# Attention scores of two batches from stacked bf16 parts, and the value products of a batch in one burst

### What does this kernel compute?

```python
x = L0_attn_x                      # (32, 256, 128), float32
xn = layernorm(x)
h = layernorm(xn, ln1_g, ln1_b)    # inside the attention block
q, k, v = split(h @ in_proj_w.T + in_proj_b)           # 16 heads of 8
scores = q @ k.T / sqrt(8) + causal_mask(rel_pos)      # per head, 256 x 256
s = xn + softmax(scores) @ v @ out_w.T + out_b
s = s + relu(layernorm(s, ln2_g, ln2_b) @ w1.T + b1) @ w2.T + b2
g = silu(token_mix(xn, W_r, W_k, W_v, mu_r, mu_k))     # sigmoid(r) * (relu(k)^2 @ W_v)
out = x + s * g
```

### Which lines change?

For the third and fourth batch the queries and keys are split into three bf16 parts (high, middle, low). The parts go to HBM and come back as two stacks in which the six products of parts that matter stand below one another on the contraction axis: 6 x 8 = 48 rows for each head, the other 80 rows filled with zeros. One bf16 product over 128 rows then gives a score tile. `kM` is no longer built for these batches. The value products of a batch stand in one burst (steps 5, 9, 13; the last batch keeps its two halves), VectorE normalises the whole batch at once, and `prob` holds six groups instead of four. The third unit of the last two groups is turned into psS0 and psS1. Projections, parts of the token mix and the addition of the second layer norm's epsilon move to other steps or engines.

```diff
-HELD = 4
+HELD = 6
...
+        whole = sb("whole", [128, 2, 2, SEQ])
+        rest = sb("rest", [128, 2, SEQ])
+        parts = sb("parts", [128, 2, PARTS, 2, SEQ], BF16)
+        qst = sb("qst", [128, 2, HEADS, SEQ], BF16)
+        kst = sb("kst", [128, 2, HEADS, SEQ], BF16)
+        parts_dram = nc.dram_tensor("parts_dram", (2, 2, PARTS, HEAD_DIM, HEADS, SEQ), BF16).ap()
...
+        def unit_bank(g, i):
+            if i == 2 and g >= ALL_GROUPS - 2:
+                return f"psS{g - (ALL_GROUPS - 2)}"
+            return f"psB{i % 2}"
...
+            def fill_rows(n):
+                for stack in (qst, kst):
+                    shape = [TILE - STACK, HEADS * SEQ // 512, 512]
+                    sp.dma_start(stack[STACK:TILE, n].rearrange("p (a h) q -> p a (h q)", h=2),
+                                 idle[STACK:TILE].unsqueeze(1).to_broadcast(shape)).then_inc(s_stack[n], 16)
+            def store_part(n, c, made):
+                sp.wait_ge(made, n + 1)
+                for i in range(2):
+                    sp.dma_start(parts_dram[n, i, c].rearrange("d h q -> h d q"),
+                                 parts[:, n, c, i]).then_inc(s_pout[n][c], 16)
+            def load_keys(n, c):
+                sp.wait_ge(s_pout[n][c], 16 * 2)
+                part = parts_dram[n, 1, c:c + 1].rearrange("c d h q -> c d (h q)")
+                sp.dma_start(kst[stack_rows(c), n], part.to_broadcast(
+                    [PARTS - c, HEAD_DIM, HEADS * SEQ])).then_inc(s_stack[n], 16)
+            def load_queries(n, c):
+                sp.wait_ge(s_pout[n][PARTS - 1 - c], 16 * 2)
+                sp.dma_start(qst[stack_rows(c), n], parts_dram[n, 0, 0:PARTS - c].rearrange(
+                    "c d h q -> (c d) (h q)")).then_inc(s_stack[n], 16)
+            def build_stack(n):
+                store_part(n, 0, s_hi)
+                store_part(n, 1, s_mid)
+                load_keys(n, 0)
+                load_queries(n, 2)
+                store_part(n, 2, s_low)
+                load_keys(n, 1)
+                load_queries(n, 1)
+                load_keys(n, 2)
+                load_queries(n, 0)
...
             sp.dma_start(cst[:, C_MLP:C_ALL], consts[:, C_MLP:C_ALL]).then_inc(s_cmlp, 16)
+            sp.wait_ge(s_idle, 1)
+            fill_rows(0)
+            fill_rows(1)
+            build_stack(0)
+            build_stack(1)
...
+            def remains(n):        # GpSimd, steps 4 and 7
+                nc.gpsimd.tensor_tensor(rest[:], whole[:, n], parts[:, n, 0], ALU.subtract).then_inc(s_rest, 1)
+            def low(n):            # GpSimd, steps 5 and 8
+                nc.gpsimd.tensor_tensor(parts[:, n, 2], rest[:], parts[:, n, 1], ALU.subtract).then_inc(s_low, 1)
+            def high(n):           # ScalarE, steps 4 and 7
+                nc.scalar.activation(parts[:, n, 0], whole[:, n], ACT.Copy).then_inc(s_hi, 1)
+            def middle(n):         # ScalarE, steps 5 and 8
+                nc.scalar.activation(parts[:, n, 1], rest[:], ACT.Copy).then_inc(s_mid, 1)
...
+            def stacked_scores(g, n, grp):
+                for j in range(GROUP):
+                    ps = claim_scores(g, j)
+                    h = GROUP * j + grp
+                    nc.tensor.matmul(ps[:, 0:TILE], qst[:, n, h, 0:TILE], kst[:, n, h, 0:TILE], start=True, stop=True)
+                    nc.tensor.matmul(ps[:, TILE:SCORES], qst[:, n, h, TILE:SEQ], kst[:, n, h, :], start=True,
+                                     stop=True).then_inc(s_sps, 1)
             def scores(g):
                 b, grp = g // GROUPS, g % GROUPS
+                if b in STACKED:
+                    if grp == 0:
+                        pe.wait_ge(s_stack[b - 2], 16 * (2 + 2 * PARTS))
+                    stacked_scores(g, b - 2, grp)
+                    return
...
-                ps = claim(f"psB{i % 2}", (s_prob, UNITS * g + i + 1))
+                ps = claim(unit_bank(g, i), (s_prob, UNITS * g + i + 1))
...
+                if s in (5, 9, 13):
+                    weigh_values(s // GROUPS - 1, (0, 1))
+                if s == 15:
+                    weigh_values(LAST, (0,))
                 if s % 2 == 1 and s >= 3:
-                    weigh_values((s - 3) // 2)
                     turn_scores(s - TURN_LAG, 2)
...
-                if s == 4:
+                if s == 3:
+                    project_qk(2)
+                if s == 5:
                     mix_r(0)
-                if s == 5:
-                    project_qk(2)
                 if s == 6:
                     mix_y(0)
+                    project_qk(3)
...
-                if s == 9:
-                    project_qk(3)
...
+            weigh_values(LAST, (1,))
             turn_middle(LATE)
-            weigh_values(2 * LAST + 1)
             up(LATE, 0)
+            attend(LAST)
             up(LATE, 1)
-            attend(LAST)
```

More of the change, by code:

```diff
@@ L47 @@
 UNITS = 3
+STACKED = range(2, BATCHES)
+PARTS = 3
+STACK = PARTS * (PARTS + 1) // 2 * HEAD_DIM
 SQUARE = 32
@@ L145, in gated_block @@
         gate = sb("gate", [128, BATCHES, SEQ])
-        qT = sb("qT", [128, BATCHES, SEQ])
-        kT = sb("kT", [128, BATCHES, SEQ])
-        kM = sb("kM", [128, BATCHES, GROUPS, SEQ])
+        qT = sb("qT", [128, 2, SEQ])
+        kT = sb("kT", [128, 2, SEQ])
+        kM = sb("kM", [128, 2, GROUPS, SEQ])
+        whole = sb("whole", [128, 2, 2, SEQ])
[4 more added lines that the diff above has]
+        parts_dram = nc.dram_tensor("parts_dram", (2, 2, PARTS, HEAD_DIM, HEADS, SEQ), BF16).ap()
         score = sb("score", [128, 2, GROUP, SCORES])
@@ L196, in gated_block @@
         s_vps, s_v = sem("s_vps"), sem("s_v")
+        s_whole, s_hi, s_rest, s_mid, s_low = sem("s_whole"), sem("s_hi"), sem("s_rest"), sem("s_mid"), sem("s_low")
+        s_pout = [[sem(f"s_pout{b}_{c}") for c in range(PARTS)] for b in STACKED]
+        s_stack = [sem(f"s_stack{b}") for b in STACKED]
         s_dx, s_xk, s_xr = sem("s_dx"), sem("s_xk"), sem("s_xr")
@@ L242, in gated_block @@
         MIX_K_BANK = ["psP", "psP"]
-        MIX_R_BANK = ["psQ", "psB1"]
+        MIX_R_BANK = ["psB1", "psB1"]
         MIX_Y_BANK = ["psQ", "psB1"]
@@ L280, in store_half, with stack_rows @@
                 sp.dma_start(ov[b, :, t], yo[:, b % 2, t]).then_inc(s_out[b], 16)
+            def fill_rows(n):
[8 more added lines that the diff above has]
+                                 parts[:, n, c, i]).then_inc(s_pout[n][c], 16)
+            def stack_rows(c):
+                first = (0, 3, 5)[c] * HEAD_DIM
+                return slice(first, first + (PARTS - c) * HEAD_DIM)
+            def load_keys(n, c):
[17 more added lines that the diff above has]
+                load_queries(n, 0)
             load_x(0)
@@ L323, in keys_apart @@
                                         ALU.mult).then_inc(s_km, 1)
+            def remains(n):
+                pool.wait_ge(s_whole, 2 * n + 2)
+                pool.wait_ge(s_hi, n + 1)
+                if n:
+                    pool.wait_ge(s_mid, n)
+                nc.gpsimd.tensor_tensor(rest[:], whole[:, n], parts[:, n, 0], ALU.subtract).then_inc(s_rest, 1)
+            def low(n):
+                pool.wait_ge(s_mid, n + 1)
+                nc.gpsimd.tensor_tensor(parts[:, n, 2], rest[:], parts[:, n, 1], ALU.subtract).then_inc(s_low, 1)
             def differences(p):
@@ L355, in power2 @@
             def power2(b):
+                pool.wait_ge(s_mv2, b + 1)
+                nc.gpsimd.tensor_scalar(lnb[:, 0], mv2[:, :, 1], EPS, 0.0, ALU.add, ALU.add).then_inc(s_var2, 1)
                 pool.wait_ge(s_var2, b + 1)
@@ L410, in _ @@
                     norm2(s // GROUPS - 1)
+                if s == 5:
+                    low(0)
                 if s < ALL_GROUPS - 1:
@@ L423, in _ @@
                     keys_apart(1)
+                if s == 4:
+                    remains(0)
                 if s == 5:
@@ L426, in _ @@
                 if s == 6:
-                    keys_apart(2)
+                    differences(1)
                 if s == 7:
-                    differences(1)
+                    remains(1)
                 if s == 8:
+                    low(1)
                     without_down(0)
                 if s == 10:
-                    keys_apart(3)
-                if s == 11:
                     square(1)
@@ L471, in queries @@
                     act.wait_ge(s_kaps, b + 1)
-                nc.scalar.activation(qT[:, b], q_source(b), ACT.Identity, scale=QSCALE, bias=bqs[:]).then_inc(s_q, 1)
+                dst, done = (whole[:, b - 2, 0], s_whole) if b in STACKED else (qT[:, b], s_q)
+                nc.scalar.activation(dst, q_source(b), ACT.Identity, scale=QSCALE, bias=bqs[:]).then_inc(done, 1)
             def keys(b):
-                nc.scalar.activation(kT[:, b], k_source(b), ACT.Identity, bias=col(C_BK)).then_inc(s_kT, 1)
+                dst, done = (whole[:, b - 2, 1], s_whole) if b in STACKED else (kT[:, b], s_kT)
```

(88 more changed lines are left out.)

### Where does the old version spend its time?

One profiled execution on the slowest core, in us unless ns is written; L12 is line 12 of the kernel. 1 busy time (PEld: TensorE's weight loads), 2 busy tenths in 40 slices (PEclk: granted clock), 3 DMA queues, 4 the chain that ended last, 5 costly groups with the idle time before them and its releaser, 6 DMA issues.

```text
span 100.5 us, 2787 instructions; the slowest of 8 cores (99.2 to 100.5 us)
## 1 busy us (share of the span) xinstructions
PE 90.4 (90%) x933; PEld 67.3 (67%) x933; DVE 76.9 (76%) x383; ACT 65.8 (65%) x149; POOL 66.9 (67%) x93
## 2 busy tenths in 40 slices
PE   5977897979999997998999999999999996999790
PEld 2334584756777776866765896889688654687680
DVE  4475959898896849998999799995886698066261
ACT  5023874999886938568997694579572996650520
POOL 7749867799341936997797098939770968922820
PEclk9999999999999999999999999999999999999999
DMA  2988995000000000000000000000020010000011
GB/s 59 145 157 279 303 355 207 22 0 0 0 10 0 0 0 10 0 0 0 3 7 0 0 0 10 0 0 0 3 55 0 0 55 0 7 3 0 0 52 52
DMA packets 3214, 4.51 MB, mean 45 GB/s; under 512 B 256, under 2 KB 2432, under 8 KB 3200
## 3 DMA queue, kind: packets, MB, share of 16 engines
q1 hardware_dynamic: 3200, 4.34, 15.7%
HBM read 3.81 MB, written 0.52 MB: 43 GB/s over the span
## 4 chain that ended last, share of the span: by engine, by line
PE 65%; DMA 10%; ACT 8%; DVE 7%; issue 4%; SPq 3%; DVEq 0%; ACTq 0%
PE psB L880 19%; DMA relA<-in_rel_qk 10%; PE psQ L1010 10%; PE psP L1049 6%; PE psS L968 5%; PE psS L971 5%; DVE score L694 5%; ACT prob L516 3%; ACT score L508 2%; PE psS L1040 2%; SPq L268 2%; PE psP L1040 2%; PE psQ L1040 2%; PE psP L931 2%; PE psS L1064 2%
## 5 line engine op out<-in xcount | busy, mean ns | idle before, releaser
L694 DVE CUSTOM_DVE_ANT_0 score<-psS,relA 128x128 f32<-128x128 f32 (+1 forms) x128 | 36.8, 352 | 7.1 <-PE psS L971 6.1
L344 POOL TENSOR_TENSOR score<-negmax,score 128x256 f32<-128x256 f32 (+2 forms) x34 | 26.1, 789 | 19.6 <-DVE negmax L694 19.6
L516 ACT ACTIVATE prob<-psB 128x512 f32<-128x512 f32 x48 | 27.4, 598 | 11.2 <-PE psB L880 11.0
L880 PE MATMUL psB<-cst,score 128*128 128x128 f32 x192 | 28.0, 280 | 2.2 <-ACT prob L516 1.9
L880 PEld LDWEIGHTS psB<-cst,score 128*128 128x128 f32 x192 | 20.7, 141 | 10.5 <-issue 6.0
L508 ACT ACTIVATE score<-score,negmax 128x128 f32<-128x128 f32 (+1 forms) x54 | 21.0, 453 | 3.6 <-DVE negmax L694 3.6
L968 PE MATMUL psS<-kM,qT 32*128 32x128 f32 x128 | 10.8, 321 | 2.0 <-DVE score L706 0.8
L1010 PE MATMUL psQ<-prob,vst 128*32 128x256 f32 (+1 forms) x256 | 12.1, 329 | 0.0
L971 PE MATMUL psS<-kM,qT 32*128 32x256 f32 x128 | 11.2, 384 | 0.0
L968 PEld LDWEIGHTS psS<-kM,qT 32*128 32x128 f32 x128 | 6.9, 183 | 6.1 <-issue 1.8
L694 DVE DVE_READ_ACCUMULATOR2_ANT negmax<- 128x1 f32 x128 | 10.5, 82 | 0.0
(11 more groups left out here) (129 smaller groups left out, 142.8 us busy)
## 6 DMA issues: line engine op xcount, KB each, us to landing
relA<-in_rel_qk SPq DMA_DIRECT2D x4, 512.0 KB, 10.3
cst<-in_consts SPq DMA_DIRECT2D x1, 704.0 KB, 10.4
xin<-in_x SPq DMA_DIRECT2D x4, 128.0 KB, 6.5
out<-yo SPq DMA_DIRECT2D x3, 128.0 KB, 1.9
cst<-in_consts SPq DMA_DIRECT2D x1, 256.0 KB, 9.7
cst<-in_consts SPq DMA_DIRECT2D x1, 200.5 KB, 4.5
out<-yo SPq DMA_DIRECT2D x2, 64.0 KB, 1.6
```

The source lines that it names most:

```text
L344: ins = nc.gpsimd.tensor_tensor(rows, top, rows, ALU.subtract)
L516: nc.scalar.activation(prob[:, g % HELD, i], bank[f"psB{i % 2}"][:], ACT.Exp).then_inc(s_prob, 1)
L694: ins = nc.vector.tensor_tensor_reduce(out=score[:, g % 2, j, keys], in0=bank[f"psS{j}"][:, keys], in1=relA[:, n % HEADS, SEQ - (t + 1) * ...
L880: return nc.tensor.transpose(dst, src, ident)
```

### How long did it take before?

| what | before |
|---|---|
| time, median of 3 runs (lowest, highest) | 101.93 us (101.61, 104.58) |
| the profiled execution: time, span of its slowest core | 102.31 us, 100.5 us |
| TensorE busy (matmul) | 90.4 us |
| VectorE busy | 76.9 us |
| GpSimd busy | 66.9 us |
| ScalarE busy | 65.8 us |
| DMA moved | 4.51 MB |
| share of TensorE in the chain that ended last | 65% |
| granted TensorE clock, mean of the core | 1.000 |

### Faster or slower?

Slower: a run takes 4.8% more time than it did.

| what | before | after |
|---|---|---|
| time, median (lowest, highest) | 102.30 us of 4 runs (101.61, 104.58) | 107.08 us of 4 runs (106.27, 107.71) |
| ratio, 95% interval | 1 | 1.048 [1.0417, 1.0543] |
| profiled execution: time, span of its slowest core | 102.31 us, 100.5 us | 107.12 us, 105.3 us |
| spans of the eight cores | 99.2 to 100.5 us | 100.7 to 105.3 us |
| TensorE, VectorE, GpSimd, ScalarE busy | 90.4, 76.9, 66.9, 65.8 us | 90.0, 72.4, 69.7, 67.7 us |

The change made the kernel 4.8% slower. In the profiled execution core 1 is the slowest, with 105.3 us, while core 2 needs 100.7 us for the same program.

A forecast was written before the change was run, and what follows sets the result against it. TensorE was taken to set the pace from the ninth step on, VectorE close behind. Sum as written: 101.93 - 1.8 (scores) - 0.6 (projections) - 0.5 (last units) + 0.4 (ScalarE) + 0.3 (burst) = 99.3 us; range 96.6 to 102.0 us.

The forecast's parts named there:

- the zeros and the trip through HBM: Filling and moving the stacks: expected off the path if the stack lands by the ninth step, so no time counted.
- The way to slower that it named: Low part, stores and late loads in sequence: first stack 4 us late, about 103.5 us; any slower result had chance 0.14.
- the burst of values: Value products in bursts of 2.9 us, VectorE waiting before normalising: 0.3 us lost for two of the bursts.
- ScalarE's passes: Four added passes on ScalarE, 2.4 us in all, mostly in the fifth to ninth step: 0.4 us lost.
- The moved projections: Projections of two batches, 0.86 us each, leave full TensorE steps for earlier, looser ones: 0.6 us gained.
- The last units in score banks: Last units placed in score banks spare TensorE a wait behind one 0.61 us exponential: 0.5 us gained.
- The scores: Stacked score products from the ninth step on: 0.64 us a step instead of 0.86 us, 1.8 us saved over eight steps.

### Why was the prediction wrong?

The forecast was 99.3 us, 2.6% faster; measured were 107.08 us, 4.8% slower. The forecast's own terms add up to 99.7 us; the slip of 0.4 us is small beside the miss. Steps are counted from 0.

**Main cause: what building the stacks puts in front of TensorE.** The changed kernel stands at 1.048 of the time before. With the same score products on stacks that cost nothing to build (no zeros, no splits, no stores and loads, the scores reading zeros) it stood at 1.0128, each against its own runs of before, so the building is worth 3.5 of the points. Most of it on the slowest core of the profiled execution is the 2.6 MB of zeros. The last constants landed 11.3 to 14.8 us after their issue instead of 10.1 to 12.7 us, TensorE stood idle for 2.5 us in step 2, and its clock then fell to 1.2 GHz: steps 2 and 3 took 13.26 us there and 8.25 us on the core that was spared. The zeros alone, added to the kernel before, made it 2.7% slower [1.0143, 1.0404]. Issued after the constants they held up the stack instead, by up to 4.0 us (1.0341). The step of the prediction that failed was that the zeros and the trip through HBM are off the path if the stack lands by the ninth step (step 8): it asked when the stack lands, and not what the zeros do to the load in flight ahead of them. The way to slower that it named had the first stack landing 4 us late, for 103.5 us. In the changed kernel the stack was late by 1.8 us at most, on two cores; the load that cost most was another, the constants.

On order in a queue the Trainium skill ("DMA: Bandwidth & Descriptors", section "Queues, rings and completion order") says that each DMA engine takes descriptors in ring order, but that data descriptors carry no barrier, so a later one may finish before an earlier one. That allows what was seen, an earlier load landing later with others behind it in the same queue; no run here shows how the two overlap in the engines.

**Second cause: the burst of values.** The prediction put it at 0.3 us, as the same work with a wait of VectorE. With stacks that cost nothing, putting the value products back into two halves for each batch took the kernel from 1.0128 to 0.9881, 2.5 points. From step 2 to the warm-keeping products in front of the last MLP a core at the full clock took 75.28 us with the burst and 73.46 us with the halves, 1.8 us; the rest comes with one core in each execution with the burst that ended 0.8 or 1.2 us after all others. The products of the odd steps had covered TensorE's waits for ScalarE. Gathered into every fourth step they left step 4 with 0.65 us of waiting for the keys' copy, and step 8 with 1.11 us for an exponential. Step 8, which holds no value products in either order, took 5.05 us against 3.94 us, more than half of the loss. Steps 9 and 13 grew by 1.3 us each, but by products that had moved there from other steps.

**ScalarE's passes**, a part of the building, were put at 0.4 us. On a core that waits for no DMA step 8 took 6.11 us, and 5.05 us without the passes: 1.06 us. Leaving out the second split alone, with the zeros issued late, took 1.05 us from steps 7 and 8. The passes themselves were sized rightly, at 2.4 us for four (0.63 us each in the trace); what counted is that the middle part stands, with a wait for GpSimd, ahead of the copy that the MLP's products need.

**The moved projections**, put at 0.6 us gained, gained nothing that shows. Step 6 on that core grew from 4.67 to 5.54 us, the 0.86 us that came in, so it was not loose. In step 4, 0.89 us of products went out and 4.06 us stayed (4.08 us before), because ScalarE's copy held TensorE up. With free stacks and the values in halves step 4 took 3.19 us, so that gain was there and the burst hid it.

**The last units in score banks**, put at 0.5 us, gained nothing: from step 14 to the warm-keeping products it was 16.45 us before and 16.68 us after.

**The scores were right**: 0.67 us for a step against 0.86 us, forecast 0.64 us. Steps 9 to 12, all stacked and one projection lighter, took 18.86 us instead of 20.30 us. With free stacks and the values in halves the whole kernel came out 1.2% faster, which is what was left of these gains when the stacks cost nothing.

**What was left out altogether is the clock.** The sum took each wait at its length. Core 1 and core 3 waited alike for the constants, 2.5 and 2.3 us; the one whose clock fell needed 13.26 us for steps 2 and 3, the other 10.46 us. The kernel's time is that of its slowest core, so a fall on one of eight is enough. The Trainium skill ("TensorE: Matmul & The Clock Gate", Part 1) names the two states, 1.2 and 2.4 GHz, and says that "the default state is throttled, and activity releases the throttle". The trace agrees on core 1, with 0.50 in 24 to 26 us, TensorE busy for all of it, after the idle stretch; core 3 stayed at 1.00 after the same stretch.

**What stays open.** Why the clock fell on one core and not on another after like waits is not shown. How the loss divides between zeros, passes and transfers depends on what else is there. Without zeros, on 48 rows, the waits around step 8 brought the clock down on six cores of the profile, and all four executions took over 105 us, with no interval; but there the score products over 48 rows cost 0.25 us a step against 128, so that this kernel is not the changed one less its zeros. With neither zeros nor burst, on 48 rows too, it still stood at 1.0108 [0.999, 1.0225], and with nothing to build and no burst at 0.9881. The kernels with free stacks compute two batches on zeros; whether that changes their time by itself was not tried.

### What carries over to other kernels?

Bytes that nobody waits for are not free while a load that somebody waits for is in flight on the same DMA engines; issue them when no such load is left, and ask then who waits for them in turn. Leaving them out is not free either, if TensorE's products then run over fewer rows than their neighbours. On a full engine, work that waits for nobody is also what covers its waits on others, so before gathering it into one burst, look in the timeline at which waits it stood behind. A gap on TensorE is to be priced with the clock that may follow it, on the slowest of all cores.

### What did the runs show of the hardware?

- The same 2.0 us without a product, from 20 to 22 us, after which TensorE had work again, was followed by a granted clock of 0.50 on core 1 of the changed kernel (22 to 28 us) and by 1.00 on core 3. On core 7 it fell to 0.50 (30 to 32 us) behind waits of 0.53 and 0.80 us, while waits of 1.30 and 0.63 us in step 8 left core 2 at 1.00.
- While the zeros, SBUF to SBUF, were under way, at first beside the last constants, all 16 DMA engines were full (share 1.09 to 1.11 in the windows shown) at 158 to 192 GB/s in the changed kernel and up to 201 GB/s in the kernel before with zeros, where the input loads had moved up to 364 GB/s on the page of after.
- Score products over 48 rows between products over 128 made a step 0.25 us longer than the same products over 128 rows: 4.84 us against 4.59 us for step 12, with TensorE idle in neither.
- The epsilon's addition over 128 x 2 values took 751 ns on VectorE before, in the mean of four (170 to 1412 ns), and 223 ns on GpSimd after.
